# Which jobs are split in three matmuls, when w1 is rounded, and how the tile loads are cut

### Which function is being tuned?

```python
def _cin_layer(h, h0, W, b):
    z = jnp.einsum('bhd,bmd->bhmd', h, h0)
    z = z.reshape(z.shape[0], -1, z.shape[-1])
    y = jnp.einsum('oc,bcd->bod', W, z) + b[None, :, None]
    return jax.nn.relu(y)
y0 = _cin_layer(h0, h0, W0, b0)                    # W0: 128 x 39*39
next_hidden, direct0 = (y0[:, :64, :], y0[:, 64:, :])
direct1 = _cin_layer(next_hidden, h0, W1, b1)      # W1: 128 x 64*39
z = jnp.sum(jnp.concatenate([direct0, direct1], axis=1), axis=-1)
h = jnp.concatenate([z, dense_ctx], axis=1)
h = jnp.maximum(h @ W_top1 + b_top1, 0.0)
h = jnp.maximum(h @ W_top2 + b_top2, 0.0)
y = h @ W_top3
```

### What does the change do?

Slots t = 6 and 7 get three more split jobs each, and GpSimd takes the rest of five. ScalarE rounds `w1` at the end of slot 0 and not in the head, VectorE takes its rest in slot 1, and TensorE waits for it at the first job of slot 2. The load of every tile is cut in two parts; each waits for the last product that read its groups two tiles earlier, where all the load waited for the last product of that tile. The top weights are loaded two tiles later, and eight matmuls whose output nobody reads are added before the head's first broadcasts.

```diff
--- before.py
+++ after.py
@@ -71,14 +71,16 @@
 GATHER_AHEAD = 3
 GATHERS_AT = (0, 0, 1, 1, 2, 3, 4, 5, 6, 7)
 POOL_FROM = 2
-POOL_LOW = POOL_LATE = [("p", 3), ("p", 7)]
+POOL_LOW = [("p", 3), ("p", 7)]
+POOL_LATE = [("p", 1), ("p", 3), ("p", 5), ("p", 7), ("p", 9)]
 POOL_LAST = [("p", 1), ("p", 4), ("p", 7)]
 X_POOL = 6
 
 
 WHOLE_HEAD = [("q", 0), ("q", 1), ("q", 2)]
 WHOLE_EARLY = [job for job in ORDER if job != LAST_Q]
-WHOLE = WHOLE_LATE = [("q", 0), ("q", 2), ("p", 0), ("p", 1), ("p", 2), ("p", 4), ("p", 6), ("p", 8)]
+WHOLE_LATE = [("q", 0), ("p", 0), ("p", 2), ("p", 4), ("p", 8)]
+WHOLE = [("q", 0), ("q", 2), ("p", 0), ("p", 1), ("p", 2), ("p", 4), ("p", 6), ("p", 8)]
 WHOLE_LAST = [("p", 0), ("p", 2)]
 LAG = 5
 LAG_FIRST = 3
@@ -92,7 +94,8 @@
 TURN_AT = (4,)
 Y_LOW_AT = 13
 Y_SPREAD_AT = (2, 5)
-TOP_LOAD_AT = 3
+TOP_LOAD_AT = 5
+WARM = 8
 Y0_AT = ORDER.index(LAST_Q) + LAG + 1
 Y1_AT = 5
 X_LOW_AT = ORDER.index(("x", 0)) + 3
@@ -122,7 +125,7 @@
 
 
 def load_parts(u):
-    return ((0, 2), (2, NG1)) if u == 0 else ((0, 4), (4, NG1)) if u == 1 else ((0, NG1),)
+    return ((0, 2), (2, NG1)) if u == 0 else ((0, 4), (4, NG1))
 
 
 def parts(job):
@@ -398,30 +401,33 @@
                 sp.dma_start(xf[:, u % 2, 0:cols(u)], rows(u).rearrange("(f s) d -> f (s d)", f=FPAD)[0:F, :])\
                   .then_inc(s_xf[u % 2], 16)
 
-            def load(u, chosen=(0, 1)):
-
+            def load(u, part):
+
+                g0, g1 = load_parts(u)[part]
                 if u >= 2:
-                    sp.wait_ge(s_prod, N_PROD[u - 2, LAST_P])
-                for part, (g0, g1) in enumerate(load_parts(u)):
-                    for m in range(XG) if part in chosen else ():
-                        one = rows(u).rearrange("(g m s) d -> m g (s d)", g=NG1, m=XG)[m:m + 1, g0:g1, :]
-                        sp.dma_start(xm[m * HB:(m + 1) * HB, u % 2, g0:g1, 0:cols(u)],
-                                     one.to_broadcast([HB, g1 - g0, cols(u)])).then_inc(s_load[u][part], 16)
+                    sp.wait_ge(s_prod, N_PROD[u - 2, ("p", NJV + g1 // 2 - 1)])
+                for m in range(XG):
+                    one = rows(u).rearrange("(g m s) d -> m g (s d)", g=NG1, m=XG)[m:m + 1, g0:g1, :]
+                    sp.dma_start(xm[m * HB:(m + 1) * HB, u % 2, g0:g1, 0:cols(u)],
+                                 one.to_broadcast([HB, g1 - g0, cols(u)])).then_inc(s_load[u][part], 16)
 
             turn(0, range(NG[0]))
             store(0)
             turn(1, range(TURN_AT[0]))
             sp.wait_ge(s_store[0], 16)
-            load(0)
+            load(0, 0)
+            load(0, 1)
             turn(1, range(TURN_AT[0], NG[1]))
             store(1)
             sp.wait_ge(s_store[1], 16)
-            load(1, (0,))
+            load(1, 0)
             for u in range(2, NT):
                 store(u)
                 sp.wait_ge(s_store[u % 2], 16 * (u // 2 + 1))
                 fetch(u)
-                load(u - 1, (1,) if u == 2 else (0, 1))
+                if u > 2:
+                    load(u - 1, 0)
+                load(u - 1, 1)
                 if u == TOP_LOAD_AT:
                     sp.wait_ge(s_zero, 2)
                     sp.dma_start(htb[0:DENSE, :], dense_d).then_inc(s_top, 16)
@@ -430,7 +436,8 @@
                     sp.dma_start(t3s[:, :], t3_d).then_inc(s_top, 16)
                     sp.dma_start(bt1s[:, :], bt1_d).then_inc(s_top, 16)
                     sp.dma_start(bt2s[:, :], bt2_d).then_inc(s_top, 16)
-            load(NT - 1)
+            load(NT - 1, 0)
+            load(NT - 1, 1)
             for part, columns in enumerate((slice(0, EARLY), slice(EARLY, B))):
                 sp.wait_ge(s_ys, part + 1)
                 sp.dma_start(out.rearrange("b a -> a b")[:, columns], ys[:, columns]).then_inc(s_out, 16)
@@ -536,11 +543,15 @@
             act.wait_ge(s_bias, 32)
             for tj in HEAD:
                 squares(*tj)
-            act.wait_ge(s_w1, 32)
-            for half in W1_HALVES:
-                act.activation(ph[:, half, :], w1s[:, half, :], ACT.Copy).then_inc(s_ph, 1)
             layer0_out(0)
             x_high(1)
+
+            def w1_high():
+
+                act.wait_ge(s_w1, 32)
+                for half in W1_HALVES:
+                    act.activation(ph[:, half, :], w1s[:, half, :], ACT.Copy).then_inc(s_ph, 1)
+
             def top_relu(stage):
 
                 if stage == 1:
@@ -576,6 +587,8 @@
                         layer1_out(t - 1)
                     if n == Y0_AT and t + 1 < NT:
                         layer0_out(t + 1)
+                    if t == 0 and job == LAST_P:
+                        w1_high()
             layer1_out(NT - 1)
 
             for k in range(1, N1 // P, 2):
@@ -641,10 +654,6 @@
                 if has_low(*tj):
                     split_low(dve, *tj, s_lo_v)
 
-            for k, half in enumerate(W1_HALVES):
-                dve.wait_ge(s_ph, k + 1)
-                dve.tensor_tensor(pl[:, half, :], w1s[:, half, :], ph[:, half, :].bitcast(F32),
-                                  ALU.subtract).then_inc(s_pl, 1)
             y_low(0)
             for t in range(NT):
                 for n, job in enumerate(order(t)):
@@ -663,6 +672,11 @@
                         y_low(t + 1)
                     if n == Y1_AT + 2 and t >= 1:
                         sum_direct1(t - 1)
+                    if n == Y1_AT + 2 and t == 1:
+                        for k, half in enumerate(W1_HALVES):
+                            dve.wait_ge(s_ph, k + 1)
+                            dve.tensor_tensor(pl[:, half, :], w1s[:, half, :], ph[:, half, :].bitcast(F32),
+                                              ALU.subtract).then_inc(s_pl, 1)
                     if n == Y1_AT + 2 and t == 0:
                         sum_direct0(0)
                     if n == Y_LOW_AT and t + 1 < NT:
@@ -778,6 +792,8 @@
             mm.then_inc(s_sums, 1)
             pe.wait_ge(s_selr, 1)
             pe.wait_ge(s_qt, 1)
+            for _ in range(WARM):
+                pe.matmul(bb[:, NB - 1, 1, :], sel[:, 0:P], sel[:, 0:C], start=True, stop=True)
             for tj in HEAD:
                 broadcast(*tj)
             pe.wait_ge(s_qw, 2)
@@ -797,6 +813,8 @@
                         broadcast(*ZJ[i])
                 while weighed <= i - (LAG_FIRST if i < len(ZJ) and ZJ[i][0] == 0 else LAG):
                     if ZJ[weighed] == (0, ("p", 0)):
+                        pe.wait_ge(s_w1, 32)
+                    if ZJ[weighed] == (POOL_FROM, order(POOL_FROM)[0]):
                         pe.wait_ge(s_pl, 2)
                     weigh(*ZJ[weighed])
                     if ZJ[weighed][0] == NT - 1 and ZJ[weighed][1] in TOP_AT:
```

### What does the profiler show before the change?

One profiled execution on the slowest core, in us unless ns is written; L12 is line 12 of the kernel. 1 busy time (PEld: TensorE's weight loads), 2 busy tenths in 40 slices (PEclk: granted clock), 3 DMA queues, 4 the chain that ended last, 5 costly groups with the idle time before them and its releaser, 6 DMA issues.

```text
span 247.9 us, 2161 instructions; the slowest of 8 cores (239.6 to 247.9 us)
## 1 busy us (share of the span) xinstructions
PE 211.0 (85%) x720; PEld 132.6 (54%) x720; DVE 156.4 (63%) x168; ACT 96.5 (39%) x134; POOL 121.0 (49%) x103
## 2 busy tenths in 40 slices
PE   0228116569999999999999999999999999998996
PEld 0217105336744545566466646655665566566985
DVE  2133207034795398789967886886698669957802
ACT  2127021052522425345635635364535344424612
POOL 3778775504385067817883888478004301603300
PEclk9999755759999999999999999999999999999999
DMA  6484746671389958953694589289859995000000
GB/s 126 115 230 102 132 89 115 108 169 18 45 118 189 262 55 117 209 101 51 147 207 67 61 199 189 39 73 195 159 57 109 198 186 96 3 0 0 0 0 4
DMA packets 29546, 26.89 MB, mean 108 GB/s; under 512 B 15292, under 2 KB 19444, under 8 KB 29534
## 3 DMA queue, kind: packets, MB, share of 16 engines
q1 hardware_dynamic: 26542, 24.64, 54.6%
q0 software_dynamic: 2560, 0.66, 3.8%
q10 hardware_dynamic: 432, 1.45, 1.8%
HBM read 25.96 MB, written 0.66 MB: 107 GB/s over the span
## 4 chain that ended last, share of the span: by engine, by line
PE 75%; another core or an unknown queue 9%; ACT 4%; DVE 4%; DMA 3%; issue 2%; POOL 1%; SPq 1%; ACTq 0%
PE y1p L725 32%; PE y0p L725 12%; PE y1p L742 5%; PE y1p L735 5%; PE y1p L736 5%; PE bb L697 5%; DMA qb<-in_qb 3%; DVE z L604 2%; ACT z L503 2%; PE y L706 1%; PE y0p L763 1%; PE bb L777 1%; ACT ph L541 1%; PE y0p L735 1%
## 5 line engine op out<-in xcount | busy, mean ns | idle before, releaser
L443 POOL DMA_INDIRECT xg<-in_table,idx x80 | 83.2, 1040 | 60.7 <-DVE z L604 41.9
L604 DVE TENSOR_TENSOR z<-xm,y 128x1024 f32<-128x1024 f32 (+1 forms) x90 | 95.7, 1098 | 15.3 <-PE y L706 11.1
L725 PE MATMUL y1p<-z,w1s 128*128 128x512 f32 (+1 forms) x232 | 98.5, 557 | 0.7 <-ACT r L524 0.7
L725 PEld LDWEIGHTS y1p<-z,w1s 128*128 128x128 f32 x232 | 44.9, 195 | 35.6 <-issue 30.4
L359 POOL TENSOR_TENSOR zl<-z,zh 128x1024 fp32r<-128x1024 f32 (+1 forms) x15 | 33.0, 2200 | 45.8 <-ACT zh L569 45.5
L503 ACT ACTIVATE z<-bb 128x1024 f32<-128x1024 f32 (+2 forms) x35 | 28.5, 838 | 51.0 <-PE bb L697 37.1
L569 ACT ACTIVATE zh<-z 128x1024 fp32r<-128x1024 f32 (+1 forms) x32 | 30.3, 951 | 35.1 <-DVE z L604 35.1
L697 PE MATMUL bb<-xt,sel 103*128 103x512 f32 (+1 forms) x61 | 29.3, 558 | 13.7 <-DVE xt L365 8.4
L725 PE MATMUL y0p<-z,qw 128*128 128x512 f32 (+1 forms) x84 | 38.1, 589 | 0.0
L359 DVE TENSOR_TENSOR zl<-z,zh 128x1024 fp32r<-128x1024 f32 (+1 forms) x23 | 26.0, 1132 | 6.2 <-ACT zh L569 6.2
L725 PEld LDWEIGHTS y0p<-z,qw 128*128 128x128 f32 x84 | 18.0, 216 | 15.1 <-issue 12.6
(11 more groups left out here) (63 smaller groups left out, 127.7 us busy)
## 6 DMA issues: line engine op xcount, KB each, us to landing
xm<-feature_rows SPq DMA_DIRECT2D x24, 640.0 KB, 15.7
xm<-feature_rows SPq DMA_DIRECT2D x8, 256.0 KB
xm<-feature_rows SPq DMA_DIRECT2D x4, 384.0 KB
xg<-in_table,idx POOLq DMA_INDIRECT x80
w1s<-in_w ACTq DMA_DIRECT2D x2, 640.0 KB
xm<-feature_rows SPq DMA_DIRECT2D x4, 320.0 KB, 6.7
feature_rows<-xg SPq DMA_DIRECT2D x7, 80.0 KB
t1s<-in_t SPq DMA_DIRECT2D x1, 512.0 KB
```

The lines of the kernel that those rows point to most:

```text
L443: pool.indirect_dma_start(xg[:, k, :], None, table, bass.IndirectOffsetOnAxis(idx[:, k:k + 1], 0))\
L604: dve.tensor_tensor(z[at], xm[:, t % 2, 2 * j:2 * j + 2, c], y2[:, v, c].unsqueeze(1).to_broadcast([P, 2, cols(t)]), ALU.mult).then_inc(s_ ...
L725: mm = pe.matmul(y[:, c0], (qw if job[0] == "q" else w1s)[r, c, :], z[r, k, k0, c0], start=(c == 0), stop=(job[0] == "p" and c == NP1 - 1))
```

### How long did it take before?

| what | value |
|---|---|
| time, 3 runs | median 254.35 us, 253.37 to 272.33 |
| the profiled execution | 249.67 us, span 247.9 us (slowest core) |
| spans of the 8 cores | 239.6 to 247.9 us |
| busy, profiled core | PE 211.0, DVE 156.4, ACT 96.5, POOL 121.0 us |
| chain that ended last | PE 75%, unknown queue 9%, ACT 4%, DVE 4%, DMA 3% |
| rounding of a p job on ACT (L569) | 951 ns, mean of 32 |
| rest of a job on DVE (L359), on POOL (L359) | 1132 ns, mean of 23; 2200 ns, mean of 15 |

### Did it help?

Slower: a run takes 1.0% more time than it did.

The kernel before took 252.32 us (median of 20 runs, 248.51 to 272.33), the changed one 254.20 us (median of 20; 251.69 to 257.09). The ratio is 1.010, with a 95% interval of 1.006 to 1.014; it compares only runs in which neither half of the cores was slowed at a lower clock, so it is not the quotient of the two medians. The change made the kernel slower, by 1%. The profiled execution of the changed kernel took 255.01 us, with a span of 253.1 us on its slowest core, 5.2 us more than the span before. The two profiled executions lie further apart than the medians (1.9 us), so the lengths of single stretches, which repeat from core to core and from profile to profile, tell more than the spans.

A forecast was written before the change was run, and what follows sets the result against it. From about 52 us on the matrix engine was taken to set the pace, so only matrix time removed there counts. 254.35 less 1.8 (splits) and 0.8 (head) gave about 251.7 us, range 247.5 to 255.5 us.

The forecast's parts named there:

- The matrix time saved: Slots 6 and 7: three more jobs split in each save 0.32 us per job, taken as 1.8 us in all.
- The added splitting falls on idle engines ... That stays off the path: Slots 6 and 7: VectorE keeps its number of subtractions, GpSimd gets 13 us more, ScalarE three roundings a slot; no cost.
- 0.8 us from the head: Head: w1's rounding leaves ScalarE (2.46 us) and its subtraction VectorE; mostly hidden by ScalarE's idling, so 0.8 us gained.
- The eight extra matmuls, put at 0: Head: the eight added matmuls run while the matrix engine idles, so they change the time by 0.
- The divided loads, 0: Tile loads: the earlier first part of each load gains 0, as the matrix engine never waits.
- The way to the other side: Last five slots: divided loads and GpSimd's subtractions come late, matrix engine waits some 1 us in each; about 257 us.

### Why was the prediction wrong?

The forecast was 251.7 us, 2.6 us less than the 254.35 us known then, with a range of 247.5 to 255.5 us. The changed kernel took 254.20 us, inside the range, but 1.9 us more than the kernel before (252.32 us in the same comparison), ratio 1.010 (1.006 to 1.014). The sign was wrong. That the time lies in the range says little: a kernel that had not changed would have been in it too.

A slot is counted here from ScalarE's reading of one tile's finished layer 1 to its reading of the next; slot 0 ends with the first reading, and slot 8 with the ninth.

**The main cause of the outcome.** In slots 6 and 7 GpSimd takes five subtractions of 2.4 us and not two. While one runs, a subtraction of VectorE with both operands in SBUF does not get on: the rest of the hidden rows took 2.47 us and the rest of the last layer-0 job 2.08 us in slot 7. The matrix engine waits for the hidden rows and for what comes behind them, and stood still for 2.3 us in that slot. With one operand of just these two subtractions read from PSUM they took 0.41 and 0.42 us, and slot 7 took 18.17 us in place of 21.23. With the late slots alone put back as they were, it took 18.93 us, as before the change; with the late slots alone changed, it took 21.2 us on all eight cores.

**The matrix time saved: right.** The prediction took 0.32 us for each of six jobs, in sum 1.8 us, for slots in which the matrix engine was saturated. When VectorE's two subtractions were freed from GpSimd, the last four slots took 78.73 us against 80.46: 1.73 us saved.

**"The added splitting falls on idle engines ... That stays off the path": this step failed.** It took GpSimd's busy time (6.30 of 20 us) as room, and VectorE's number of subtractions as VectorE's time. Busy shares tell how long an engine works, not what others cannot do meanwhile. GpSimd's subtractions grew from 33.0 to 48.3 us; they cost VectorE 3.6 us in slot 7 alone (busy 19.09 us, and 15.46 when freed), and VectorE was the engine with little room (17.01 of 20 us). Slots 5 to 7 together got 2.4 us longer by it. A second loss came on top on some cores: the clock stood at 1.2 GHz for 3.4 us early in slot 8 on three of the four later cores, and the slot took 17.7 us there, in place of 16.1. It came after the waits of slot 7, but these do not explain it alone: the other five cores had a slot 7 of the same 21.2 us and kept the full clock in slot 8.

**0.8 us from the head: not seen.** The prediction let the rounding of w1 leave the head and took a part of its 2.46 us. In the profiles one half of the cores ends slot 0 about 10 us later than the other. With the rounding in the head (three kernels' profiles, 12 cores in each half) the later half ended it at 64.9 us on average and the earlier at 54.5; with the rounding moved (four kernels, 16 cores in each half) at 64.6 and 55.2. Single cores lie up to 4 us from these means, so a gain of 0.8 us could hide there, but none shows. The prediction had named what can swallow it: ScalarE idled behind the rounding in the head, 9.73 us on the slowest core, and up to 17.51 us at the same point of the changed head. The eight extra matmuls, put at 0, are in this comparison too and were not tried alone.

**The divided loads, 0: true only of the core that was looked at.** The matrix engine was all but saturated from 52 us on in the slowest core. On four others it waited for the load of the third tile, and slot 2 took 27.4 to 30.6 us. After the change it took 23.1 to 24.1 on all eight, with slot 1 up to 1.8 us longer on two of them. As those four cores mostly end earlier than the others (239.6 to 245.3 against 243.5 to 247.9 us), it should be worth little to the slowest: with everything but the late slots changed the median was 250.86 us (247.82 to 253.24) against 252.03 (250.06 to 252.63), which is no difference that can be told. Moving the top weights alone did not cure slot 2 (up to 28.4 us) and did not change the time (252.10 against 251.29 us, with overlapping runs).

**The way to the other side.** The prediction named waits behind the divided loads and GpSimd's subtractions, some 1 us in each of the last five slots, about 257 us. The direction and the engine were right, the mechanism was not. The matrix engine waited 3.1 us in slots 6 and 7: 1.45 us for VectorE, 0.86 and 0.81 us for GpSimd. With VectorE freed all of it was gone, although GpSimd had the same subtractions: its results had been late because VectorE was held.

**What stays open.** What makes one half of the cores reach slot 0's end about 10 us later than the other, in all kernels here, is not settled; it was cores 0 to 3 in the profile before and cores 4 to 7 in the profile after. That the divided loads are the cure of slot 2 rests on seven kernels' traces, not on a run with them alone. Why the clock fell in slot 8 on three cores only is open. So is whether the parts other than the late slots gain anything: with them alone changed, slots 5 to 7 got 2.4 us longer on all eight cores; on the three cores with the lower clock the loss to the end of slot 8 was 4.0 us; and the medians of the two kernels differ by 1.9 us.

### What carries over to other kernels?

Before work goes to GpSimd because it is idle, look at what VectorE has with two operands in SBUF: each such instruction can be held for what is left of the one that GpSimd is running (up to 2.1 us here), and a short one with a consumer that waits suffers most. Reading one operand from PSUM took this wait away; that run read other values there, so a kernel that gains by it would need the right ones in PSUM, and none was built. In a profile, compare an instruction's length with that of the same shape elsewhere; time spent waiting for GpSimd is counted as busy. And look at slots on every core, not only on the slowest.

### What did the runs show of the hardware beyond that?

In the head, work can be recorded as done long before the next engine goes on with it. On core 5 of the changed kernel the timeline has TensorE's last product for the first tile's layer 0, and then ScalarE's reading of the sum, which by the kernel's code waits for that product alone:

```profile
26.79 0.47 PE L746 MATMUL y0p<-zh,qh 128*128 128x256 f32 x1
...
41.05 0.47 ACT L524 ACTIVATE yhl<-y0p,bias 64x256 fp32r<-64x256 f32 x1 [17.51 <-remote]
```

The product is recorded as ended by 27.3 us, the reading starts at 41.05 us, after 17.51 us without work, released by something the profile does not name. What held it is open. In the profiles of the kernel before and of the changed one such waits of ScalarE stood only on the four later cores (cores 0 to 3 and cores 4 to 7), and only in the first 52 us.

On cores 0 to 3 of the changed kernel the granted clock fell to 0.81, between its two levels, in four stretches, as in these windows of core 0 (88.8 to 94.9 us, and the stretch behind it):

```profile
88.80:94.90 6.10, 6.10 (x16) 3.31 (x15) 4.00 (x4) 2.31 (x3) 5.17 (x5) 0.81 1.08 208
95.00:110.00 15.00, 15.00 (x51) 9.46 (x50) 13.09 (x13) 7.98 (x10) 7.13 (x7) 1.00 0.52 102
```

The engine was busy throughout. The transfers' share was 1.08 in the stretch with the lower clock and 0.52 in the other, but the two do not belong together: in the fourth such stretch of core 2, at 160.5 to 162 us, the share was 0.00 at the same clock of 0.81. Slots 2 to 5 took 23.9 to 24.4 us there in place of 23.1 to 23.5. As these cores ended 9.5 to 11.2 us before the slowest, it cost nothing here; none of the other kernels' traces shows it.
